# A small GpSimd memset between consecutive indirect writes of the edge filing

**Profile.** One profiled execution on the slowest core, in us unless ns is written; L12 is line 12 of the kernel. 1 busy time (PEld: TensorE's weight loads), 2 busy tenths in 40 slices (PEclk: granted clock), 3 DMA queues, 4 the chain that ended last, 5 costly groups with the idle time before them and its releaser, 6 DMA issues.

```text
span 1698.2 us, 49722 instructions
## 1 busy us (share of the span) xinstructions
PE 1361.4 (80%) x20633; PEld 1252.6 (74%) x20634; DVE 1133.0 (67%) x3467; ACT 603.7 (36%) x1401; POOL 758.5 (45%) x806
## 2 busy tenths in 40 slices
PE   5766654747474799988999999699999977899994
PEld 5645543536363688978999999598989867898994
DVE  8756554645455644475555556689999876889886
ACT  0035533535353522123344434366566642000000
POOL 0777777777777500012444443000000003798994
PEclk7656756667566699988999999699999987999997
DMA  9338665756566755655878885666666412444442
GB/s 361 92 131 298 220 220 183 256 184 239 204 216 220 281 220 203 250 215 220 309 297 303 306 305 204 229 235 215 233 228 211 163 61 87 148 178 180 165 166 61
DMA packets 89281, 360.78 MB, mean 212 GB/s; under 512 B 24935, under 2 KB 38426, under 8 KB 82074
## 3 DMA queue, kind: packets, MB, share of 16 engines
q1 hardware_dynamic: 75739, 349.84, 56.7%
q0 software_dynamic: 13312, 7.69, 1.8%
HBM read 250.77 MB, written 106.68 MB: 210 GB/s over the span
## 4 chain that ended last, share of the span: by engine, by line
PE 43%; POOL 26%; DVE 13%; issue 10%; ACT 4%; DMA 2%; SPq 1%; POOLq 0%; DVEq 0%; ACTq 0%
POOL recs L2173 23%; PE ps L2900 9%; PE ps L2554 7%; PE ps L2888 7%; PE ps L3490 6%; PE ps L3155 5%; PE ps L3504 2%; PE ps L3140 2%; DMA recs<-arena 2%; DVE arena L3552 2%; SPq L464 1%; POOL arena L3543 1%; DVE arena L3098 1%; POOL arena L3540 1%; DVE arena L3099 1%
## 5 line engine op out<-in xcount | busy, mean ns | idle before, releaser
L2173 POOL DMA_INDIRECT recs<-arena x416 | 413.2, 993 | 166.0 <-issue 125.0
L3540 POOL TENSOR_TENSOR arena<-arena 128x512 f32<-128x512 f32 x100 | 117.6, 1176 | 395.5 <-DVE arena L3613 395.5
L2958 POOL CAST arena<-arena 128x512 f32<-128x512 bf16 (+1 forms) x175 | 118.6, 679 | 348.8 <-DMA arena<-hot_out 175.3
L3490 PE MATMUL ps<-arena 125*128 125x64 bf16 x5850 | 191.2, 194 | 15.4 <-issue 10.2
L3490 PEld LDWEIGHTS ps<-arena 125*128 125x128 bf16 x5850 | 186.0, 98 | 16.6 <-issue 10.6
L3033 DVE TENSOR_TENSOR arena<-ps,arena 128x512 f32<-128x512 f32 (+1 forms) x175 | 114.1, 653 | 117.8 <-PE ps L2888 114.7
L2900 PE MATMUL ps<-arena 128*128 128x125 f32 x1300 | 182.2, 282 | 0.0
L2986 ACT ACTIVATE arena<-arena 128x512 f32<-128x512 f32 (+1 forms) x175 | 105.0, 601 | 171.1 <-DVE arena L3033 171.1
L2900 PEld LDWEIGHTS ps<-arena 128*128 128x128 f32 x1300 | 158.8, 192 | 0.0
L2301 DVE TENSOR_TENSOR arena<-arena 128x25 f32<-128x25 int32 x25 | 4.9, 196 | 212.7 <-DMA arena<-recs 185.4
L2554 PE MATMUL ps<-agg,arena 125*128 125x193 bf16 (+1 forms) x1250 | 142.0, 285 | 1.1 <-DVE yn L2572 1.1
(11 more groups left out here) (379 smaller groups left out, 2609.0 us busy)
## 6 DMA issues: line engine op xcount, KB each, us to landing
arena<-ids_out SPq DMA_DIRECT2D x100, 832.0 KB, 6.4
arena<-hot_out SPq DMA_DIRECT2D x75, 832.0 KB, 6.2
arena<-e_out SPq DMA_DIRECT2D x25, 1664.0 KB, 7.0
arena<-adj_out SPq DMA_DIRECT2D x41, 800.0 KB, 6.8
e_out<-arena SPq DMA_DIRECT2D x25, 1024.0 KB
hot_out<-arena SPq DMA_DIRECT2D x25, 832.0 KB
adj_out<-arena SPq DMA_DIRECT2D x25, 800.0 KB, 5.7
e_out<-arena SPq DMA_DIRECT2D x25, 640.0 KB
```

What stands on the lines that cost most here:

```text
L2173: nc.gpsimd.indirect_dma_start(out=recs, out_offset=bass.IndirectOffsetOnAxis(ap=slot_row[:, t:t + 1], axis=0), in_=rec_in[:, t, :], in_of ...
L2958: nc.gpsimd.tensor_copy(hot_e[s % NH][:, 0:len(js), :], hot_in[d % 2][:, js[0]:js[0] + len(js), :])\
L3490: ins = M(bank(step % 4, C, k * C), hot_r[d % 2][r][0:NP_, j * SLOTS:(j + 1) * SLOTS], px3[:, block_of(d, j), piece, r * C:(r + 1) * C], s ...
L3540: nc.gpsimd.tensor_tensor(x[:, 1, 0:m], x[:, 0, 0:m], hi(x[:, 0, :])[:, 0:m], ALU.subtract)\
```

**Starting point.**

| what | us |
|---|---|
| median of 3 runs | 1702.91 |
| the profiled execution, its own time | 1701.18 |
| its span | 1698.2 |
| GpSimd busy in the span | 758.5 (45%) |
| indirect writes: busy, 416 of them | 413.2 |
| DVE, PE, ACT busy | 1133.0, 1361.4, 603.7 |

**Reference program.**

```python
edge_index = jnp.stack([src, dst])
x = layernorm(x + gin(x, edge_index, ...))                 # 3 rounds of segment_sum(x[src], dst)
x = layernorm(x + edge_mlp(x, edge_index, edge_attr_32, ...))  # scatter_mean of an MLP of x[src], edge_attr
x = layernorm(x + attention(x, src, dst, ...))             # softmax over the edges of each dst
x = layernorm(x + relational(x, src, dst, edge_type_3, edge_weight, ...))
```

**Change tried.** In part 1 only, after each indirect write of a chunk but the last one, GpSimd clears `bnst`, a tile of 64 partitions by 8 float32 elements that nothing else uses before the last layer. That is 12 memsets in each of 24 chunks, 288 in all. Each of them signals the semaphore `spaced`, and each but the first waits until the memsets before it are counted there.

```diff
                     nc.gpsimd.indirect_dma_start(
                         out=recs, out_offset=bass.IndirectOffsetOnAxis(ap=slot_row[:, t:t + 1], axis=0),
                         in_=rec_in[:, t, :], in_offset=None).then_inc(sem(f"filed{c % 2}"), 16)
+                    if part and t % CHUNK < CHUNK - 1:
+                        if t > QUARTER:
+                            pool.wait_ge(sem("spaced"), t - t // CHUNK - (QUARTER - QUARTER // CHUNK))
+                        nc.gpsimd.memset(bnst[:, :], 0.0).then_inc(sem("spaced"), 1)
```

**After the run.** The kernel needs nearly the same time, 0.18% more.

With the 288 memsets the kernel took 1704.6 us (median of 27 runs, 1701.64 to 1710.57), without them 1701.75 us (28 runs, 1699.21 to 1705.2). The ratio is 1.0018, with a 95% interval from 1.001 to 1.0025, so 1.7 to 4.3 us more. The profiled execution took 1702.57 us, its span was 1699.6 us.

The account below looks back on a forecast made before the run. The prediction took GpSimd's filing by indirect writes to set the pace; 288 memsets at 0.10 us added 29 us, put at 27 us with shorter chunk-end waits, giving 1730 us, range 1650 to 1760 us.

Parts of the forecast that it names:

- the memset's 0.10 us comes on top: Between indirect writes in GpSimd's filing: the 0.30 us stays and no memset time is hidden, 288 x 0.10 = 29 us.
- 27 us in place of 29 us: At chunk ends of the filing: the few waits for landings get a little shorter, so the sum is 27 us.
- what is added to the filing arrives almost whole at the end: GpSimd's filing sets the pace and blocks are read as chunks are filed, so added time reaches the kernel's end.
- The added wait is met when reached: The wait before each memset is for a memset over a microsecond old, so it is already met.
- If the memset fits into the 0.30 us, nothing changes: Case at the gap between indirect writes: time unchanged; chance of within 0.2% put at 0.10.
- which may stretch a memset: DVE is busy over half of this time and writes the same memory, which may lengthen GpSimd's memsets; no separate size.
- A gap both before and after the memset: Rival at the indirect writes: the gap arises twice, 0.40 us each, 115 us more, 1818 us; thought unlikely.
- The way to the other side: Rival: a memset replaces the 0.30 us between successive indirect writes, saving 0.20 us each, 58 us, 1645 us; chance of faster 0.24.

**Why the prediction was wrong: the memset ran in the idle 0.30 us between two writes.**

The main cause: GpSimd is idle for 0.30 us between two indirect writes, and an undisturbed memset of 64x8 elements takes 0.12 to 0.13 us and runs wholly inside that time. In the mean the writes went from 1.275 us to 1.283 us from start to start, the filing's second part (the 312 writes among which the memsets stand) from 396.60 to 398.98 us, and the kernel from 1701.75 to 1704.6 us (ratio 1.0018, 1.001 to 1.0025).

- *"I take it that the 0.30 us belongs to the start or the end of an indirect write and stays, and that the memset's 0.10 us comes on top, no part of it hidden: 288 x 0.10 = 29 us."* This is the step that failed. The memset's length was put nearly right (0.12 to 0.13 us undisturbed, 0.146 us in the mean, 42 us in all). Only about 0.01 us of it per write reached the filing. The memset starts at the end of the write, without delay, and of the 0.30 us no more than about 0.165 us has to come after it. Replacing it by a longer one showed where this ends: a memset of 0.345 us moved the next write from 0.305 to 0.509 us after the last, and the kernel to 1755.83 us; one of 0.544 us moved it to 0.707 us, and the kernel to 1814.05 us, against 1700.0 us. In both the memset plus 0.165 us gives the distance. The rows could have warned: a distance that is 0.30 us after every write, whatever else goes on, looks like a delay and not like work, and then it is open whether another kind of instruction pays it. Why the 0.30 us are there is still open.
- *27 us in place of 29 us, as the waits for landings at chunk ends would get shorter.* This had no ground. Before the change the 23 distances from one chunk to the next were 0.30 to 0.31 us, like all others, so there was no wait to shorten.
- *"... what is added to the filing arrives almost whole at the end."* Right, and shown. With the memset of 0.544 us the last write started 114.9 us later and the kernel ended 114 us later. With that of 0.345 us it was 58.3 and 56 us. The memset's small cost isn't the work of a path with slack.
- *The added wait is met when reached.* Right: with the increments and the waits alone, no memset, part 1 of the filing took 397.13 us, 0.5 us more than before, and the kernel had a ratio of 1.0001 (0.9989 to 1.0012).
- *"If the memset fits into the 0.30 us, nothing changes."* This was named, and the chance of a time within 0.2% was put at 0.10; it is nearly what happened. "Nothing" was 2.4 us short on the filing. Of that, 1.0 us are three single gaps (told below), and the other distances between writes did not change. Some 1.4 us are the indirect writes themselves, which took 0.975 us in the mean against 0.970 us. They also took longer, 0.973 us, with the increments and waits alone, so this can't be laid to the memset with certainty.
- *"DVE ... writes the same memory, which may stretch a memset."* It did, and next to nothing came of it. 86 of the 288 memsets took 0.18 us or more, 174 took 0.12 to 0.13 us, and after all but three of the 288 the next write still started at most 0.32 us after the last. Of the 111 memsets of 0.15 us or more, 109 ran beside DVE's `TENSOR_SCALAR` instructions that make the one-hot matrices; of the 177 shorter ones 18 did. Where a long run of these begins, at 194.5 us, the memset goes from 0.13 to 0.22 us and no idle time is printed behind it:

```profile
193.26 0.13 POOL L2179 MEMSET bnst<- 64x8 f32 x1
...
194.55 0.22 POOL L2179 MEMSET bnst<- 64x8 f32 x1
194.86 0.96 POOL L2173 DMA_INDIRECT recs<-arena  x1
```

  The Trainium skill, page "SBUF — State Buffer", section "Who interferes with whom", says that DVE's `tensor_scalar` in a two-port mode and GpSimd keep each other from a shared pair of ports for a whole instruction. The rows agree in direction, with 0.06 us more per memset, and so does DVE's side: with memsets of 0.544 us the two `TENSOR_SCALAR` lines were busy for 183.2 and 189.8 us, against 126.9 and 129.0 us before. No run here parted the ports from another cause.
- *A gap both before and after the memset, 0.40 us each time, 1818 us.* It did not come: there is no gap before the memset, and with it the next write started 0.308 us after the last in the mean.
- *The way to the other side, 1645 us: the 0.30 us is the price of two indirect writes in direct succession.* Wrong as well. With one memset, two memsets or an increment in between, no write started sooner than 0.30 us after the last.

**What to carry to other kernels.**

Fixed idle time before each of a row of like instructions is not a cost that every added instruction pays again, nor one that it removes: find out which part of it runs beside other work. Here it let GpSimd run a memset of up to about 0.14 us per indirect write for next to nothing. Of the long memsets all that was over this reached the end of the kernel, 288 times. Price an instruction added to a paced queue by how far it moves the next start, not by its busy time: 42 us of added busy time were worth 3 us, and 157 us (288 x 0.544) were worth 114 us.

**What the runs showed of the hardware that I had not expected.**

The three long gaps of the changed kernel lie at the writes numbered 112, 216 and 320 (counted from 0), exactly 104 apart. Write 104 is the first of part 1. The second of the three gaps, in the timeline of GpSimd after the change:

```profile
329.73 0.99 POOL L2173 DMA_INDIRECT recs<-arena  x1
330.72 0.19 POOL L2179 MEMSET bnst<- 64x8 f32 x1
331.37 0.98 POOL L2173 DMA_INDIRECT recs<-arena  x1 [0.46 <-issue]
```

0.65 us from write to write in place of 0.31. The kernel with two memsets has its three (0.66 to 0.67 us) at the same three writes, and that with 128x256 elements has one at each of them too (0.62 to 0.63 us), besides one at write 153. With 128x512 elements the distance at the three writes is the usual 0.70 us, longer than these gaps, so they could not show. Its own four long gaps (0.84 to 0.85 us) lie elsewhere, at 154, 219, 349 and 414, and are of another kind: the memset itself took 0.68 us in place of 0.54, and the next write came the usual 0.17 us after it. The one at write 153 with 128x256 elements is like these, with a memset of 0.47 us. Before the change, and with the increments alone, no gap is over 0.32 us. So something seems to come round with the count of the writes, and does not show when GpSimd does nothing between them. What it is was not tried.

A memset can start 0.03 us after the one before it (two of 0.12 and 0.11 us were done within 0.14 us), while an indirect write starts 0.16 us after the end of a long memset at the soonest. Small memsets overlap among themselves. An indirect write overlapped with memsets ahead of it once, when two small ones were stretched to 0.43 and 0.40 us.
